# A phase-attention layer with a butterfly FFN on eight cores: rms rows of three units by DMA, squares on GpSimd, PSUM copies on ScalarE, and another order of the side work

**Profile.** How to read it: one execution, slowest core, us unless ns; L and a number is a source line. 1 busy time by engine, 2 the same in 40 slices (tenths; PEclk the granted TensorE clock), 3 DMA queues, 4 the chain that set the end, 5 groups by cost and what they waited for, 6 DMA issues and landing times.

```text
span 92.7 us, 3676 instructions; the slowest of 8 cores (91.3 to 92.7 us)
## 1 busy us (share of the span) xinstructions
PE 77.5 (84%) x1367; PEld 51.0 (55%) x1367; DVE 61.2 (66%) x130; ACT 57.1 (62%) x85; POOL 41.9 (45%) x90
## 2 busy tenths in 40 slices
PE   1987949999919999999999999978897976779910
PEld 1753425599907836544544567645675564647800
DVE  4699797599999699829989898937212323232440
ACT  0525569997994487789889987774545653030400
POOL 4996008998789889779879000000000200001220
PEclk9999999999997599999999999999999999999995
DMA  0988927003620740000055004156200000000011
GB/s 10 275 164 234 254 64 250 7 7 91 188 71 0 191 148 7 0 7 0 15 157 174 0 11 115 33 141 175 63 7 0 11 0 7 0 7 0 4 41 34
DMA packets 7226, 6.87 MB, mean 74 GB/s; under 512 B 1314, under 2 KB 6308, under 8 KB 7204
## 3 DMA queue, kind: packets, MB, share of 16 engines
q1 hardware_dynamic: 6628, 6.32, 24.4%
q10 hardware_dynamic: 576, 0.27, 1.4%
HBM read 2.91 MB, written 0.13 MB: 33 GB/s over the span
## 4 chain that ended last, share of the span: by engine, by line
PE 37%; DVE 16%; DMA 16%; issue 14%; SPq 6%; ACT 6%; DVEq 1%; POOLq 1%; POOL 1%; ACTq 0%
DMA xT_sb<-xT 8%; PE ps_o L538 8%; PE ps_m L377 6%; PE ps_s L511 6%; PE ps_m L396 5%; DMA kq_words<-parts 4%; DMA kq_words<-first_parts 4%; SPq L338 2%; PE ps_s L370 2%; DVE hi_a L948 2%; DVE hi_b L948 2%; DVE up_feat L950 2%; ACT L727 1%; DVE up_feat L1008 1%; ACT soft L661 1%
## 5 line engine op out<-in xcount | busy, mean ns | idle before, releaser
L696 ACT ACTIVATE prob<-ps_s 128x960 f32<-128x960 f32 (+11 forms) x42 | 34.9, 862 | 13.4 <-PE ps_s L516 13.1
L538 PE MATMUL ps_o<-prob,v_ext 128*9 128x256 f32 (+15 forms) x512 | 23.1, 281 | 0.3 <-issue 0.3
L837 POOL TENSOR_TENSOR rstd<-lnv,minus_half 128x1 f32<-128x1 f32 x4 | 2.2, 555 | 36.8 <-DVE lnv L987 36.8
L511 PE MATMUL ps_s<-kq_words 64*128 64x256 f16 (+15 forms) x256 | 15.2, 224 | 3.0 <-DMA kq_words<-first_parts 2.0
L511 PEld LDWEIGHTS ps_s<-kq_words 64*128 64x128 f16 x256 | 6.6, 94 | 14.0 <-issue 13.9
L538 PEld LDWEIGHTS ps_o<-prob,v_ext 128*9 128x9 f32 x512 | 8.3, 89 | 4.3 <-issue 0.8
L516 PE MATMUL ps_s<-one_hot,mask_keys 64*128 64x32 bf16 (+5 forms) x84 | 8.0, 184 | 0.1
L708 ACT ACTIVATE hidT<-ps_s,up_bias_sb 128x128 f32<-128x128 f32 x8 | 2.3, 368 | 8.1 <-PE ps_s L589 4.6
L370 PE MATMUL ps_s<-xT_sb,w_sb 128*128 128x512 f32 (+1 forms) x12 | 5.1, 534 | 1.0 <-DMA xT_sb<-xT 1.0
L783 POOL TENSOR_TENSOR lo_wide<-lo_mat,over 128x128 f32<-128x128 f32 x8 | 5.4, 700 | 0.3
L402 PE MATMUL ps_m<-zeros 128*128 128x256 bf16 x18 | 3.6, 390 | 1.9 <-DVE zeros L1038 1.9
(11 more groups left out here) (151 smaller groups left out, 159.5 us busy)
## 6 DMA issues: line engine op xcount, KB each, us to landing
kq_words<-parts SPq DMA_DIRECT2D x18, 128.0 KB, 2.5
xT_sb<-xT SPq DMA_DIRECT2D x4, 256.0 KB, 6.1
kq_words<-first_parts SPq DMA_DIRECT2D x6, 128.0 KB, 2.6
lo_sb<-lo_coef SPq DMA_DIRECT2D x1, 512.0 KB, 7.4
kq_words<-parts SPq DMA_DIRECT2D x6, 64.0 KB, 2.3
up_feat<-up_x SPq DMA_DIRECT2D x1, 258.0 KB, 3.0
w_sb<-w_in ACTq DMA_DIRECT2D x2, 128.0 KB, 4.7
down_feat<-down_x SPq DMA_DIRECT2D x1, 256.0 KB, 2.7
```

Of the source, the lines that this page charges most:

```text
L511: pe.matmul(ps_s[:, 2 * s + b, i * w:(i + 1) * w], kq[rows, sl.first + i, keys], kq[rows, sl.first + i, EDGE * kt:NQ], start=(i == 0), sto ...
L538: ins = pe.matmul(ps_o[32 * j:32 * j + VW, blk // HALVES, at + a:at + NQ], v_ext[:, sl.kt, h, :], prob[:, sl.n % NPROB, h % 2, col:col + s ...
L696: ins = act.activation(prob[:, sl.n % NPROB, :, 0:n], ps_s[:, 2 * s:2 * s + 2, 0:n], ACT.Exp, scale=DOWN)
```

**Starting point.**

| | us |
|---|---|
| median of 3 runs | 95.0 (94.96 to 95.27) |
| the profiled execution | 94.3 |
| its span on the slowest core | 92.7 (cores: 91.3 to 92.7) |
| TensorE busy | 77.5 (84%) |
| VectorE busy | 61.2 (66%) |
| ScalarE busy | 57.1 (62%) |
| GpSimd busy | 41.9 (45%) |

**Task.**

```python
q_amp = softplus(x @ Wq_amp.T); k_amp = softplus(x @ Wk_amp.T)          # by heads of 8
q_phi = pi * tanh(x @ Wq_phi.T); k_phi = pi * tanh(x @ Wk_phi.T)
q_amp = q_amp / sqrt(mean(q_amp * q_amp, -1) + 1e-6)                    # k_amp likewise
scores = (q_amp*cos(q_phi) . k_amp*cos(k_phi) + q_amp*sin(q_phi) . k_amp*sin(k_phi)) / sqrt(8)
scores = where(causal, scores * exp(score_log_scale), -inf)
x = layernorm(x + (softmax(scores) @ v) @ Wo.T)
h = butterfly(x @ W_exp + b_exp, up_weights)      # 9 stages of 2x2 mixes over 512 features
h = butterfly(gelu(h + up_bias), down_weights)
x = layernorm(x + h @ W_con + b_con + down_bias)
```

**Change tried.**

- The spreads of units 2 to 4 no longer run on TensorE. Their rows (compact) are stored to DRAM by three DMAs and read back by six that repeat each row over the rows of its head, into rms_wide, which normalise reads.
- All amplitude projections come before the first phase projection, whose weights are now loaded on the other queue, behind x. All squares are made on GpSimd instead of the first two on VectorE. The scales are taken earlier on VectorE, ScalarE and GpSimd.
- The butterfly coefficients are loaded in parts, those of the up side first. The two highest stages of a butterfly (hi_stage) use multiplies by a scalar for each row and a fused multiply-add.
- The copies of down_mid, down_lo and up_turn from PSUM go from VectorE to ScalarE, between exponentials. The steps stand at other slots; the highest up stages stand behind the last unit.
- The warm-up matmuls ahead of the loop go from 20 to 40, the zeroing of ps_o stands before the loop, and each hidden block of the first half signals by itself.
- A path for masking edges on GpSimd is prepared and is empty (NO_EDGES): every mask stays on TensorE.

```diff
@@ -68,11 +68,12 @@
...
-STEPS = ((("spread", 2), 0), (("spread", 3), 1), (("spread", 4), 5), (("up_lo", 0), 7), (("up_lo", 1), 9), (("up_mid", 0), 13), (("up_mid", 1), 15),
-         (("up_turn", 0), 24), (("up_turn", 1), 25), (("down_mid", 0), 27), (("down_mid", 1), 28), (("down_lo", 0), 33), (("down_lo", 1), 34), (("o_turn", 0), 36),
-         (("attn_turn", 0), 37), (("wo", 0), 38), (("x1_turn", 0), 40))
+STEPS = ((("up_lo", 0), 0), (("up_lo", 1), 1), (("up_mid", 0), 5), (("up_mid", 1), 6),
+         (("down_mid", 0), 22), (("down_mid", 1), 23), (("down_lo", 0), 26), (("down_lo", 1), 27), (("o_turn", 0), 35),
+         (("attn_turn", 0), 36), (("wo", 0), 37), (("up_turn", 0), 38), (("up_turn", 1), 39), (("x1_turn", 0), 40))
...
-WARM = 20
+WARM = 40
...
@@ -307,14 +313,18 @@
...
             for u in range(NU):
                 sp.dma_start(xT_sb[:, UNITS[u]], xT[:, UNITS[u]]).then_inc(x_loaded[u], 16)
+            sp.dma_start(w_sb[:, 2:4, :], w_in[:, 2:4, :]).then_inc(phi_w_loaded, 16)
             sp.dma_start(w_sb[:, 4, :], w_in[:, 4, :]).then_inc(v_w_loaded, 16)
             sp.dma_start(lead_sb[:, :], lead).then_inc(lead_loaded, 16)
-            sp.dma_start(lo_sb[:, :, :, :, :], lo_coef).then_inc(coef_loaded, 16)
-            sp.dma_start(mid_sb[:, :, :, :, :], mid_coef).then_inc(coef_loaded, 16)
-            sp.dma_start(hi_sb[:, :, :, :, :], hi_coef).then_inc(coef_loaded, 16)
-            sp.wait_ge(coef_loaded, 16 * 3)
-            sp.dma_start(down_feat[:, :, :], down_x).then_inc(ffn_loaded, 16)
-            sp.dma_start(up_feat[:, :, :], up_x).then_inc(ffn_loaded, 16)
+            sp.dma_start(edge_keep[:, :], edge_lead).then_inc(lead_loaded, 16)
+            sp.dma_start(lo_sb[:, 0, :, :, :], lo_coef[:, 0, :, :, :]).then_inc(up_coef_loaded, 16)
+            sp.dma_start(mid_sb[:, 0, :, :, :], mid_coef[:, 0, :, :, :]).then_inc(up_coef_loaded, 16)
+            sp.wait_ge(up_coef_loaded, 16 * 2)
+            sp.dma_start(up_feat[:, :, :], up_x).then_inc(up_loaded, 16)
+            sp.dma_start(hi_sb[:, :, :, :, :], hi_coef).then_inc(hi_coef_loaded, 16)
+            sp.dma_start(down_feat[:, :, :], down_x).then_inc(down_loaded, 16)
+            sp.dma_start(lo_sb[:, 1, :, :, :], lo_coef[:, 1, :, :, :]).then_inc(down_coef_loaded, 16)
+            sp.dma_start(mid_sb[:, 1, :, :, :], mid_coef[:, 1, :, :, :]).then_inc(down_coef_loaded, 16)
             sp.dma_start(wo_sb[:, :], wo).then_inc(tail_loaded, 16)
             sp.dma_start(up_bias_sb[:, :], up_bias).then_inc(tail_loaded, 16)
             sp.dma_start(out_bias_sb[:, :], out_biases).then_inc(tail_loaded, 16)
@@ -329,7 +339,22 @@
...
                 sp.dma_start(kq[4 + cs:P:KSTEP, :, UNITS[0]], first_parts[:, 2, cs, :]).then_inc(first_placed, 16)
+            sp.wait_ge(rms_done, 2)
+            for u in range(2, NU):
+                sp.dma_start(rms_rows[u - 2].rearrange("r (c n) -> c r n", c=STRIPS), compact[:, STRIP_AT[u]:STRIP_AT[u + 1]]).then_inc(rms_stored, 16)
+
+            def spread_rows(u):
+
+                for a in (0, 1):
+                    rows = rms_rows[u - 2][a * PAIRS:(a + 1) * PAIRS, :]
+                    sp.dma_start(rms_wide[a * HROWS:(a + 1) * HROWS, UNITS[u].start - UNITS[2].start:UNITS[u].stop - UNITS[2].start],
+                                 rows[None, :, :].broadcast_to([HD, PAIRS, WIDTH[u]])).then_inc(rms_spread[u - 2], 16)
+
             for i in range(1, NU):
+                if i == 2:
+                    sp.wait_ge(rms_stored, 16 * (NU - 2))
+                    for late in range(2, NU):
+                        spread_rows(late)
                 u = UNIT_ORDER[i]
                 cols = slice(UNITS[u].start - BANK, UNITS[u].stop - BANK)
                 for cs in (1, 0):
@@ -379,10 +404,7 @@
...
             def mean_squares(u):
                 n = WIDTH[u] // STRIPS
-                if u < 2:
-                    pe.wait_ge(squared, u + 1)
-                else:
-                    pe.wait_ge(squared_late, u - 1)
+                pe.wait_ge(squared, u + 1)
...
@@ -485,11 +505,11 @@
...
                     for b in range(HB):
-                        pe.wait_ge(hid_ready, 1 + s[1] * (b + 1))
+                        pe.wait_ge(hid_ready, s[1] * HB + b + 1)
                         ins = pe.matmul(m[:, 0:D], hidT[:, s[1], b, :], down_feat[:, b, :], start=False, stop=(b == HB - 1))
                     ins.then_inc(y_made, 1)
...
-            def values(sl):
+            def values(sl, cut):
                 if sl.n == 0:
                     pe.wait_ge(ones_ready, 1)
-                    values_stand(2)
-                    pe.wait_ge(tanh_done, NU)
-                    for t in range(QT):
-                        pe.matmul(ps_o[:, t, :], zeros[:, 0:P], zeros[:, :], start=True, stop=False)
...
@@ -575,8 +596,7 @@
...
                 for b in range(HB):
-                    ins = pe.matmul(hidden_bank(0, b), up_w[:, b * P:(b + 1) * P], x1T[:, 0:P], start=True, stop=True)
-                ins.then_inc(hid_made, 1)
+                    pe.matmul(hidden_bank(0, b), up_w[:, b * P:(b + 1) * P], x1T[:, 0:P], start=True, stop=True).then_inc(hid_made, 1)
...
@@ -599,13 +619,10 @@
...
-            amplitudes(0)
-            amplitudes(1)
+            for u in range(NU):
+                amplitudes(u)
             pe.wait_ge(phi_w_loaded, 16)
             phases(0)
-            amplitudes(2)
-            amplitudes(3)
-            amplitudes(4)
             pe.wait_ge(heads_ready, 1)
             mean_squares(0)
             mean_squares(1)
@@ -632,22 +649,25 @@
             make_values(2)
             pe.wait_ge(tanh_done, 4)
             keep_warm(ps_s[:, 0, :], WARM)
+            values_stand(2)
+            pe.wait_ge(tanh_done, NU)
+            for t in range(QT):
+                pe.matmul(ps_o[:, t, :], zeros[:, 0:P], zeros[:, :], start=True, stop=False)
...
         def _(act):
             act.dma_start(w_sb[:, 0:2, :], w_in[:, 0:2, :]).then_inc(amp_w_loaded, 16)
-            act.dma_start(w_sb[:, 2:4, :], w_in[:, 2:4, :]).then_inc(phi_w_loaded, 16)
...
+            def copy_out(s, out, columns):
+
+                b, k = misc[s]
+                act.wait_ge(misc_full[b], k + 1)
+                act.activation(out, ps_m[:, b, 0:columns].rearrange("p (i f) -> p i f", i=2), ACT.Copy).then_inc(misc_free[b], 1)
+
+            def copies_at(n):
+
+                for s in after[n]:
+                    if s[0] in ("down_mid", "down_lo"):
+                        copy_out(s, down_feat[:, 2 * s[1]:2 * s[1] + 2, :], 2 * D)
+                    elif s[0] == "up_turn":
+                        copy_out(s, up_w[:, 2 * s[1] * P:2 * (s[1] + 1) * P].rearrange("p (i f) -> p i f", i=2), 2 * P)
+
             def exps(by_head):
                 if by_head:
                     act.wait_ge(scales_ready, 1)
                 for sl in slots:
+                    if sl.n >= 2:
+                        copies_at(sl.n - 2)
                     act.wait_ge(scores_ready, sl.n + 1)
                     if sl.n >= NPROB:
...
@@ -698,16 +734,13 @@
...
             def gelus():
                 act.preload_act_table_set(TABLE_GELU)
+                act.wait_ge(up_bias_ready, 1)
                 for t in range(QT):
                     for b in range(HB):
-                        if t == 0 and b == 0:
-                            act.wait_ge(hid_made, 1)
-                        elif t:
-                            act.wait_ge(hid_made, b + 2)
+                        act.wait_ge(hid_made, t * HB + b + 1)
                         m = hidden_bank(t, b)
                         ins = act.activation(hidT[:, t, b, :], m, ACT.Gelu, bias=up_bias_sb[:, b:b + 1])
-                        if t or b == HB - 1:
-                            ins.then_inc(hid_ready, 1)
+                        ins.then_inc(hid_ready, 1)
             act.wait_ge(consts_ready, 1)
             soft_exp(0)
@@ -717,13 +750,13 @@
             soft_log(1)
             soft_exp(3)
             soft_log(2)
+            act.wait_ge(scales_split, 1)
+            act.activation(q_scale[:, :], q_scale[:, :], ACT.Exp)
+            act.activation(head_scale[:, :], head_scale[:, :], ACT.Exp).then_inc(scales_exp, 1)
             soft_exp(4)
             soft_log(3)
             rms_of(0)
             soft_log(4)
-            act.wait_ge(scales_split, 1)
-            act.activation(q_scale[:, :], q_scale[:, :], ACT.Exp)
-            act.activation(head_scale[:, :], head_scale[:, :], ACT.Exp).then_inc(scales_exp, 1)
             act.preload_act_table_set(TABLE_SIN_TANH)
             for u in range(NU):
                 tanh(u)
...
+            def square(u):
+                pool.wait_ge(amp_sum, u + 1)
+                pool.tensor_tensor(soft[:, UNITS[u]], amp[:, UNITS[u]], amp[:, UNITS[u]], ALU.mult).then_inc(squared, 1)
...
             pool.wait_ge(scale_max, 1)
...
-
-            def square(u):
-                pool.wait_ge(amp_sum, u + 1)
```

(190 more changed lines are left out.)

36 lines of the change are left out of this document (14 added, 22 removed).

**After the run.**

| | before | after |
|---|---|---|
| median | 95.0 us (94.65 to 96.51, 5 runs) | 96.36 us (95.58 to 96.59, 5 runs) |
| span of the slowest core, profiled execution | 92.7 us | 94.2 us |
| median core's span, same executions | 92.1 us | 90.9 us |

What follows compares the result with a forecast made beforehand. TensorE's steps between slots were taken to set the attention loop's pace. Spreads -4.4, wait -0.5, copies and coupling +1.2, squares -0.4, warm-up +0.3, signals -0.4 sum to -4.2 us: 95.0 becomes 90.8 us, between 88.8 and 93.0.

Steps and rivals of the forecast that it cites:

- The round trip by DMA is hidden behind other work of VectorE: Rms values of units 2 to 4 return by DMA while VectorE has other work, which should hide the round trip.
- The wait for placed parts goes: Attention loop: up stages moved behind the units let units 3 and 4 be placed early, removing the 0.53 us wait.
- way to slower: Down steps await butterfly matrices, ScalarE copies delay exponentials, broadcast DMAs delay unit 2: 5 us, giving 95.8 us; slower 0.06.
- The spreads are worth 4.4 us: Taking the spreads of units 2 to 4 out of TensorE's first slots saves about 4.4 us with overlaps.
- 40 warm-up matmuls cost up to 0.3 us: Ahead of the loop, twenty more warm matmuls end about when the first placement lands: nothing, or 0.3 us lost.
- 0.4 us won by the squares: Squares move from VectorE's early chain to GpSimd; VectorE's next bound comes earlier, mean squares slightly later: 0.4 us won.
- Single signals give 0.4 us at the end: At the kernel's end, single signals for each hidden block save 0.4 us.
- six copies on ScalarE and a tighter coupling: Attention loop: copies moved from VectorE use ScalarE's shrinking idle time, and the two engines couple more tightly: 1.2 us lost.

**Why the prediction was wrong.**

**The main cause.** The prediction was 4.2 us less; measured was 1.3% more. The kernel reached slot 24 of the 42 slots of the attention loop early, at about 50 us, but unit 2 of the keys, which that slot reads first, was not placed. TensorE waited 0.6 to 1.1 us for it on five cores and 2.6 and 2.7 us on two. On these two its granted clock fell to the 1.2 GHz level behind the wait (a mean of 0.57 over 4 us), and they ended at 93.4 and 94.2 us while the others ended at 90.0 to 91.6. The time is that of the slowest core. With only VectorE's order changed, so that it makes unit 2 before it waits for the rms rows of units 4 and 3, no core waits there, and the kernel took 92.3 us against 94.1 before (ratio 0.9795), and 92.5 against 94.3 on another chip (0.9798). With unit 2 held back by a further 1.39 us the ratio was 1.0256, and each of five executions had a core above 94 us. That accounts for the late cores wherever a trace was kept, and the counts of late cores in the other executions fit it. It does not account for all of the miss: even where no core was late, the change gave 1.9% (ratio 0.981) and not 4.4%, for the reasons further down.

**The slowest core after against the slowest before, step by step.** It was ready for slot 24 at 50.2 us, 2.4 us sooner than before (52.6). The wait of 2.73 us turned that into 0.3 us later. Slots 24 to 32 took 9.0 us in both, where an undisturbed core of the changed kernel took 7.7. Behind slot 32 another 1.2 us were lost: 0.3 to the last exponential, 0.7 from there to the last values, 0.2 behind the loop. Together that is the 1.5 us from 92.7 to 94.2.

**"The round trip by DMA is hidden behind other work of VectorE": this step failed.** The prediction let the three units' rms rows come back by DMA while VectorE was busy. On the slowest core the stores of the rows were issued from 27.3 us; the reads stood in the same queue behind the placing of unit 1 and were issued only from 34.9 us. VectorE then waited 0.3 us for the rows of unit 2 and 1.44 us for those of unit 3, which landed at 41.5 us, 4.55 us after their issue. It multiplies the rows of all three units in before it turns unit 2, so unit 2 stood still meanwhile; its turning, splitting and placing end at 52.7 us.

**"The wait for placed parts goes": it moved.** Before, the wait was 0.5 us at slot 32 on the slowest core. The prediction looked at units 3 and 4, which were indeed placed in time, and did not time unit 2 against a slot 24 for which TensorE is now ready 1.2 to 2.8 us earlier, core by core. It named late rows as a part of its way to slower, with 95.8 us, close to what was measured, but gave "slower" a chance of 0.06. That way also held late butterfly matrices and held-back exponentials, and it left out the clock.

**The clock.** On core 7 the wait cost more than its length: the core reached it 0.4 us behind core 2, waited 1.8 us longer, and its last exponential ended 3.9 us behind. Of the remaining 1.7 us, 1.3 were lost between slots 24 and 32, which took 9.0 us against 7.7, in the stretch at the lower clock; the last 0.4 came later, at the high clock. The Trainium skill, in "TensorE: Matmul & The Clock Gate", section "Part 1: The HAM clock gate", gives 1.2 GHz as the state after idle time and 2.4 GHz as the busy one; the matmuls of 0.58 and 1.08 us, where a core without a long wait took 0.38 and 0.62, agree.

**"The spreads are worth 4.4 us": the mechanism was right, and a part was lost again.** From the first scores to slot 24, the wait left aside, the loop took 23.3 to 25.4 us before and 21.2 to 21.3 after. With the spreads put back on TensorE, in slots 7 to 9, it took 25.8 us on six cores, and these ended at 93.2 to 93.7 us instead of 90 to 91.6. So 4.5 us at slot 24 were about 3 at the end. Most of the difference lies in stands of TensorE late in the loop, told below, which are 0 to 0.8 us by core there and 1.9 to 2.8 without the spreads. Two of the three costs that the prediction added up, 1.50 and 2.08 us, had been taken while the clock was at its lower level; at the high level the same spreads took 1.13 and 1.16 us.

**"40 warm-up matmuls cost up to 0.3 us", "0.4 us won by the squares": the loop started later.** The first scores started at 28.5 to 29.0 us, against 26.5 to 27.9 before. With 20 warm-up matmuls again it was 27.7 to 28.4, so only a part is theirs, and no gain of the squares shows. Before, five of eight cores ran their first slots at the low clock (0.79 from 28 to 36 us on the slowest); in the changed kernel none did, but with 20 of the matmuls none of 16 cores did either, so that is not the longer warm-up's doing. With 20 of them and unit 2 first, the kernel took 91.5 us against 92.3 with 40, on one chip; the two intervals overlap.

**"Single signals give 0.4 us at the end": did not show.** From the end of the loop on TensorE to the end of the core it was 15.0 to 15.7 us before and 15.6 to 16.3 after. With 20 warm-up matmuls it was 15.2 to 15.5: on every core a stand of 0.4 to 0.9 us ahead of the first hidden block, for which the profile shows no releaser, was gone when unit 2 came first with 20 instead of 40. And TensorE's own stream stood still more often late in the loop: waits of its value matmuls that the profile puts down to nothing ("issue") sum to 0.3 to 1.3 us by core before and 1.9 to 2.8 after. With unit 2 first they are still 1.6 to 2.3 us. Both together, with the later start, are why the change gives 1.9% and not 4.4% even where no core is late. They were not removed one by one.

**What the copies cost.** The prediction took 1.2 us for six copies on ScalarE and a tighter coupling. They took 0.38 us each, and the exponentials' idle time went from 13.4 to 13.8 us. They were not tried apart.

**What stays open.** The changed kernel gave 1.0128 on the first occasion and 0.981 and 0.985 on two others. On the one chip where it ran beside the kernel with unit 2 first, they took 93.7 and 92.5 us and the intervals overlap; late cores came in two of six executions against none of five, and the middle core ended at 90.5 us against 89.8. On the four cores whose clock fell behind the wait, the last transfer that places unit 2 took about 1 us longer (3.4 to 3.8 us) than on the eleven that waited less (2.3 to 2.65); why it did, in one execution and not in the next, was not found. The late cores of executions without a profile are known by span and mean clock alone. With 20 warm-up matmuls alone no late core came in six executions, but on a chip where the changed kernel was not run beside it, so whether the longer warm-up makes late cores more frequent is not settled. What the "issue" stands are is not shown either.

**What to carry to other kernels.**

When a change speeds up one stage, time every input of the later stages anew: the slot that reads it now comes earlier, and the input may come later. Let an engine finish what is read first before it waits for anything that is read later; with that one reordering no core was late in eight executions, and the ratio to the kernel before was 0.98 on both chips where it ran. On several cores the slowest one counts, so look at the spread of the spans over executions: a wait with little slack costs most where it is longest, and behind the waits of 2 us and more here another 1.3 to 1.5 us went to TensorE's lower clock. And compare two versions on one chip and in one go: the same kernel gave a ratio of 1.013 in one place and 0.98 in another.

**What the runs showed of the hardware that was not expected.**

- Waits of 0.4 to 1.6 us at slot 24 left the clock at the high level, in the kernel with unit 2 held back; waits of 2.0 and 2.7 us in the same execution were followed by a stretch at the low level, and these cores ended at 93.7 and 94.2 us, the rest at 90.5 to 92.6. The length of one wait does not settle it: with unit 2 first, one core fell to the low level behind a stand of 1.68 us.
- Within a group of 32 small matmuls that wait for nothing among themselves, TensorE stood for 1.40 us. Here it is on core 7 of the changed kernel; all eight cores stood for 1.13 or 1.40 us at this place, and with unit 2 first as well:

```profile
70.60 0.34 PE L559 MATMUL ps_o<-prob,v_ext 128*9 128x16 f32 x25
72.34 0.23 PE L559 MATMUL ps_o<-prob,v_ext 128*9 128x16 f32 x7 [1.40 <-issue]
```
